# Attention on one TensorE: transposes as pairs of 64-row tiles, in phases of two chunks

### What does this kernel compute?

```python
xn = _layernorm(x)
q, k, val = proj(Wq), proj(Wk), proj(Wv)          # each (4, 16, 2048, 16)
R_hat = (1 + exp(v)) / (1 + exp(v - w * abs(i - j)))
scores = relu(einsum('bhqd,bhkd->bhqk', q, k)) * R_hat[None]
scores = where(causal, -inf, scores)
attn = softmax(scores / sqrt(16), axis=-1)
ctx = einsum('bhqk,bhkd->bhqd', attn, val)
x = x + (ctx @ Wo + bo) + _L0_ffn_ref(xn, ...)
```

### Which lines change?

Chunks are transposed in pairs. Each 128x128 block is transposed as two tiles of 64 rows (partitions 0 to 63 and 64 to 127), each against its own 64x64 piece of the identity, and each into a bank of its own: bank 0 gets the first 64 query columns of all eight blocks of the pair, bank 1 the other 64. `probs` holds the two halves side by side, and an output product reads its 128 columns as two pieces of 64. The output products come after every second chunk in place of every eighth, and all scores are made in four 32-column strips, between the transposes of a pair and the output products of the pair before. Folds and the context's transposes and projections move to the end of such a phase.

```diff
--- before.py
+++ after.py
@@ -568,7 +568,8 @@
 SM_SCALE = 1.0 / HD ** 0.5
 NU = B * H
 NTB = 3
-NPROB = 12
+NPAIR = 6
+HALF = P // 2
 NTOP = 32
 
 
@@ -590,7 +591,7 @@
         rows = [sb(f"rows{i}", [P, QUAD, (i + 1) * QUAD * P]) for i in range(NQ)]
         top = sb("row_max", [P, NTOP])
         unused = sb("unused", [P, NTOP])
-        probs = [sb(f"probs{i}", [P, CHUNK]) for i in range(NPROB)]
+        probs = [sb(f"probs{i}", [P, 2, CHUNK]) for i in range(NPAIR)]
         o_parts = [sb(f"o_parts{i}", [P, NQ, P]) for i in range(2)]
         o_t = [sb(f"o_t{i}", [P, QT, QW]) for i in range(2)]
         inv = sb("inv", [P, 2, QT])
@@ -650,25 +651,26 @@
 
         freed = [max([-1] + [row_free(x) for x in range(max(0, s - 8), s)]) for s in range(NS)]
 
-        BATCH, LAG_P, LAG_E, LAG_F = 8, 2, 1, 4
-        LEAD, T_SHARE = 84, 0.625
+        BATCH, LAG_P, LAG_E, LAG_F = 2, 2, 1, 4
+        LEAD = 92
         batch_after = {c: range(c - LAG_P - BATCH + 1, c - LAG_P + 1) for c in range(BATCH - 1 + LAG_P, NC, BATCH)}
         batch_after[NC - 1] = range(max(max(ks) for ks in batch_after.values()) + 1, NC) if NC - 1 not in batch_after else range(min(batch_after[NC - 1]), NC)
         output_at = {k: c for c, ks in batch_after.items() for k in ks}
+        boundary = lambda c: min(x for x in batch_after if x >= min(c, NC - 1))
         evac_after, fold_after, ctx_after, proj_after = {}, {}, {}, {}
         for u in range(NU):
             for half in range(2):
                 c = output_at[last_of_half[u, half]]
-                evac_after.setdefault(min(c + LAG_E, NC - 1), []).append((u, half))
-            fold_after.setdefault(min(c + LAG_F, NC - 1), []).append(u)
+                evac_after.setdefault(min((c + LAG_E) | 1, NC - 1), []).append((u, half))
+            fold_after.setdefault(boundary(c + LAG_F), []).append(u)
         evacs_before = {c: sum(output_at[last_of_half[u, half]] < c for u in range(NU) for half in range(2)) for c in batch_after}
         for b in range(B):
             for g in range(GB):
                 c = first_chunk[H * (b + 1) + 3 * g + 2] if b + 1 < B else NC
                 for d in range(DT):
-                    ctx_after.setdefault(min(c + 3 + 8 * d, NC - 1), []).append((b, g, d))
+                    ctx_after.setdefault(boundary(c + 3 + 8 * d), []).append((b, g, d))
                 for half in range(2):
-                    proj_after.setdefault(min(c + 19 + 8 * half, NC - 1), []).append((b, g, half))
+                    proj_after.setdefault(boundary(c + 19 + 8 * half), []).append((b, g, half))
 
         made, made_at = 0, {}
         def next_slots(c, progress):
@@ -677,14 +679,12 @@
             while made < NS and (key_blocks[made] <= progress + LEAD or c == NC - 1) and (made < 2 or row_free(made - 2) <= c):
                 made += 1
             return range(first, made)
-        slots_first, slots_after, slots_between = next_slots(-1, 0), {}, {}
+        slots_first, slots_between = next_slots(-1, 0), {}
         outputs = 0
         for c in range(NC):
-            slots_after[c] = next_slots(c, QUAD * (T_SHARE * (c + 1) + (1 - T_SHARE) * outputs))
             for k in batch_after.get(c, ()):
+                slots_between[k] = next_slots(c, QUAD * outputs)
                 outputs += 1
-                if k % 2 and k != batch_after[c][-1]:
-                    slots_between[k] = next_slots(c, QUAD * (T_SHARE * (c + 1) + (1 - T_SHARE) * outputs))
             made_at[c] = made
         assert made == NS
         norm_before, add_after = {}, {}
@@ -697,7 +697,8 @@
 
         ring, read_count = [], {}
         for c in range(NC):
-            ring.append(("chunk", c))
+            if c % 2:
+                ring += [("half", (c // 2, h)) for h in range(2)]
             if c < NC - 1:
                 ring += [("fold", u) for u in fold_after.get(c, ())]
                 ring += [("ctx", k) for k in ctx_after.get(c, ())]
@@ -801,10 +802,10 @@
                 act_e.wait_ge(t_psum, ring_at[kind, i] + 1)
                 nc.scalar.activation(dst, src, func, scale=scale).then_inc(t_read, 1)
 
-            def exponent(c):
-                if c >= NPROB:
-                    act_e.wait_ge(pv_done, c - NPROB + 1)
-                read("chunk", c, probs[c % NPROB][:], bank_of("chunk", c), ACT.Exp, SM_SCALE)
+            def exponent(j, h):
+                if j >= NPAIR:
+                    act_e.wait_ge(pv_done, 2 * (j - NPAIR) + 2)
+                read("half", (j, h), probs[j % NPAIR][:, h, :], bank_of("half", (j, h)), ACT.Exp, SM_SCALE)
 
             def accumulated(u, half):
                 q1, q0 = pairs[half]
@@ -828,8 +829,9 @@
                     act_e.wait_ge(t_psum, ring_at["proj", (n // GB if n % GB >= 2 else b - 1, (n - 2) % GB, 1)] + 1)
                 read("ctx", (b, g, d), ctxT[n % 2][:, d, :], bank_of("ctx", (b, g, d)), ACT.Copy)
 
-            for c in range(NC):
-                exponent(c)
+            for c in range(1, NC, 2):
+                for h in range(2):
+                    exponent(c // 2, h)
                 if c == NC - 1:
                     break
                 for u, half in evac_after.get(c, ()):
@@ -853,7 +855,7 @@
                 if s == first_slot[u]:
                     dve.wait_ge(factor_in[u % 2], 16 * (u // 2 + 1))
                 if row_free(s) > freed[s]:
-                    dve.wait_ge(t_psum, ring_at["chunk", row_free(s)] + 1)
+                    dve.wait_ge(t_psum, ring_at["half", (row_free(s) // 2, 1)] + 1)
                 if k0:
                     dve.wait_ge(scaled, s)
                 dve.wait_ge(s_psum, s + 1)
@@ -912,22 +914,21 @@
             mm = nc.tensor.matmul
             pe.wait_ge(consts, 2)
 
-            def scores(s, strips=1):
+            def scores(s):
                 n, k0, kn = slots[s]
                 u, q, r = tiles[n]
                 if s == first_slot[u]:
                     pe.wait_ge(qk_in[u % 2], 16 * LOADS * (u // 2 + 1))
                 if s >= 2:
                     pe.wait_ge(scaled, s - 1)
-                w = P // strips
                 for i, k in enumerate(range(k0, k0 + kn, G)):
                     wd = min(G, k0 + kn - k)
-                    for a in range(0, P, w):
+                    for a in range(0, P, QW):
                         at = (QUAD * q + r) * P + a
-                        last = mm(ps[a:a + w, 2 * (s % 2) + i, 0:wd], qx[u % 2][:, at:at + w], kx[u % 2][:, k:k + wd], start=True, stop=True)
+                        last = mm(ps[a:a + QW, 2 * (s % 2) + i, 0:wd], qx[u % 2][:, at:at + QW], kx[u % 2][:, k:k + wd], start=True, stop=True)
                 last.then_inc(s_psum, 1)
 
-            def transposed(c):
+            def wait_for_rows(c):
                 u, half, blocks = chunks[c]
                 for q in sorted({q for q, r, k in blocks}):
                     n = tile_at[u, q, QUAD - 1]
@@ -935,11 +936,26 @@
                         pe.wait_ge(row_done, n + 1)
                     if blocks[-1][2] >= QUAD * q:
                         pe.wait_ge(diag_done, n + 1)
-                wait_for_bank(pe, "chunk", c)
-                for q, r, k in blocks:
-                    at = strip(q, r) * P
-                    last = nc.tensor.transpose(bank_of("chunk", c)[:, at:at + P], rows[q][:, r, k * P:(k + 1) * P], ident[:])
-                last.then_inc(t_psum, 1)
+
+            def transposed(j):
+                for c in (2 * j, 2 * j + 1):
+                    wait_for_rows(c)
+                for h in range(2):
+                    wait_for_bank(pe, "half", (j, h))
+                last = {}
+                for c in (2 * j, 2 * j + 1):
+                    u, half, blocks = chunks[c]
+                    for q, r, k in blocks:
+                        at = (QUAD * (c % 2) + strip(q, r)) * HALF
+                        for h, own in enumerate((slice(0, HALF), slice(HALF, P))):
+                            last[h] = nc.tensor.transpose(bank_of("half", (j, h))[:, at:at + HALF], rows[q][own, r, k * P:(k + 1) * P], ident[own, own])
+                        if c % 2 and (q, r, k) == blocks[-1]:
+                            last[0].then_inc(t_psum, 1)
+                            last[1].then_inc(t_psum, 1)
+
+            def probs_of(c, a):
+                at = (QUAD * (c % 2) + a) * HALF
+                return probs[c // 2 % NPAIR][:, :, at:at + HALF]
 
             def output(c):
                 u, half, blocks = chunks[c]
@@ -947,10 +963,10 @@
                     pe.wait_ge(vx_done, u + 1)
                 if c == min(batch_after[output_at[c]]) and evacs_before[output_at[c]]:
                     pe.wait_ge(o_done, evacs_before[output_at[c]])
-                pe.wait_ge(t_read, read_count["chunk", c])
+                pe.wait_ge(t_read, read_count["half", (c // 2, 1)])
                 for q, r, k in blocks:
                     a = strip(q, r)
```

(11 more changed lines are left out.)

### What does the profiler show before the change?

One profiled execution on the slowest core, in us unless ns is written; L12 is line 12 of the kernel. 1 busy time (PEld: TensorE's weight loads), 2 busy tenths in 40 slices (PEclk: granted clock), 3 DMA queues, 4 the chain that ended last, 5 costly groups with the idle time before them and its releaser, 6 DMA issues. The chain is left out here.

```text
span 3846.4 us, 91300 instructions
## 1 busy us (share of the span) xinstructions
PE 3742.8 (97%) x36049; PEld 2621.6 (68%) x36049; DVE 2786.6 (72%) x5593; ACT 1637.7 (43%) x3138; POOL 843.2 (22%) x1486
## 2 busy tenths in 40 slices
PE   7999999999999999989999999999999999999999
PEld 3555555555555555568887788888888888788887
DVE  4444444444444444189999999999999999999996
ACT  3222222222222222046555555555555556555554
POOL 1333333333333333311111111111111111111110
PEclk9999999999999999989999999999999999999999
DMA  3111110111101110232222222223222223222221
GB/s 103 33 33 33 33 33 27 33 33 33 33 27 33 33 33 21 56 107 66 66 67 63 63 60 79 78 75 97 59 72 78 72 74 93 59 73 79 78 75 39
DMA packets 111180, 221.30 MB, mean 58 GB/s; under 512 B 8160, under 2 KB 85472, under 8 KB 102624
## 3 DMA queue, kind: packets, MB, share of 16 engines
q1 hardware_dynamic: 110816, 216.19, 19.2%
HBM read 165.70 MB, written 50.47 MB: 56 GB/s over the span
## 5 line engine op out<-in xcount | busy, mean ns | idle before, releaser
L802 ACT ACTIVATE probs<-ps_attn 128x512 f32<-128x512 f32 x2176 | 1183.8, 599 | 891.0 <-PE ps_attn L941 880.6
L941 PE MATMUL ps_attn<-ident,rows 128*128 128x128 f32 x8704 | 1165.1, 275 | 0.5
L941 PEld LDWEIGHTS ps_attn<-ident,rows 128*128 128x128 f32 x8704 | 986.6, 141 | 174.1 <-issue 59.4
L872 DVE TENSOR_SCALAR rows<-rows,row_max 128x1664 f32<-128x1664 f32 (+15 forms) x1024 | 801.4, 783 | 0.0
L795 POOL TENSOR_SCALAR_AFFINE_SELECT rows<-rows 128x128 f32<-128x128 f32 x1024 | 299.9, 293 | 1838.0 <-DVE rows L872 1838.0
L441 DVE TENSOR_TENSOR act<-ps,silu_w 128x512 f32<-128x512 f32 x256 | 175.2, 689 | 641.8 <-POOL silu_w L238 641.8
L953 PE MATMUL ps_attn<-probs,vx 128*32 128x128 f32 x17408 | 596.0, 274 | 0.0
L238 POOL TENSOR_TENSOR silu_w<-silu,weightT 128x512 f32<-128x512 f32 x256 | 338.5, 1322 | 1068.0 <-ACT silu L312 1067.2
L953 PEld LDWEIGHTS ps_attn<-probs,vx 128*32 128x32 f32 x17408 | 467.4, 110 | 116.6 <-issue 70.0
L863 DVE CUSTOM_DVE_ANT_0 rows<-ps_attn,early 128x1024 f32<-128x1024 f32 (+7 forms) x512 | 504.7, 986 | 29.9 <-PE ps_attn L927 24.1
L863 DVE CUSTOM_DVE_ANT_0 rows<-ps_attn,factor 128x1024 f32<-128x1024 f32 (+7 forms) x512 | 504.4, 985 | 17.4 <-PE ps_attn L927 12.0
(11 more groups left out here) (105 smaller groups left out, 2981.0 us busy)
## 6 DMA issues: line engine op xcount, KB each, us to landing
early<-table SPq DMA_DIRECT2D x32, 1024.0 KB, 19.2
factor<-table SPq DMA_DIRECT2D x32, 1024.0 KB, 19.2
q_parts<-early SPq DMA_DIRECT2D x96, 128.0 KB
k_parts<-early SPq DMA_DIRECT2D x96, 128.0 KB
early<-q_parts SPq DMA_DIRECT2D x32, 384.0 KB
early<-k_parts SPq DMA_DIRECT2D x64, 192.0 KB
qx<-q_parts SPq DMA_DIRECT2D x32, 384.0 KB
kx<-k_parts SPq DMA_DIRECT2D x64, 192.0 KB
```

Of the source, the lines that this page charges most:

```text
L802: nc.scalar.activation(dst, src, func, scale=scale).then_inc(t_read, 1)
L872: nc.vector.tensor_scalar(row, row, 0.0, top[:, s % NTOP:s % NTOP + 1], ALU.max, ALU.subtract).then_inc(row_done, 1)
L941: last = nc.tensor.transpose(bank_of("chunk", c)[:, at:at + P], rows[q][:, r, k * P:(k + 1) * P], ident[:])
```

### How fast was the old version?

| | |
|---|---|
| time, median of 3 | 3847.53 us |
| the profiled execution's own time, its span | 3848.17 us, 3846.4 us |
| PE (matmul) busy | 3742.8 us, 97% |
| PEld (weight load) busy | 2621.6 us, 68% |
| DVE busy | 2786.6 us, 72% |
| ACT busy | 1637.7 us, 43% |
| POOL busy | 843.2 us, 22% |
| mean granted TensorE clock | 0.996 of full speed |

### Did it help?

The kernel now needs 3.9% more time.

The changed kernel takes 3999.69 us (median of four runs, 3989.68 to 4004.27), the kernel before in the same session 3847.49 us: a ratio of 1.0392, interval 1.0372 to 1.0413, so it is slower by 152 us. The profiled execution took 4004.27 us.

What follows compares the result with a forecast made beforehand. VectorE was taken to bound the attention stage, with 60 us idle as the most to gain; a bit over half back, less the stricter order's cost, gave 35 us: 3847.5 - 35 = 3812 us, range 3792 to 3900.

Steps and rivals of the forecast that it cites:

- VectorE would set the pace alone: Attention stage: TensorE loses 230 us of demand net and falls below VectorE, whose 60 us idle is the most to gain.
- Two 64-row tiles do work at the same time: TensorE's transposes in the attention stage: each block costs half of 0.109 us, 475 us less over 8704 blocks.
- 816 more changes: TensorE's changes of tiling there and back, about 0.3 us each, once in two chunks instead of eight: 245 us more.
- the stricter order of phases: Attention stage: an unsized cost taken off the bit over half of VectorE's 60 us idle expected back, leaving 35 us.
- The way to the other side: TensorE's row tiles don't overlap, 816 changes paid in full: about 170 us more, 4020 us; slower by over 0.2%: 0.27.

### Why was the prediction wrong?

The prediction was that VectorE would set the pace alone and that the kernel would gain 35 us, to 3812 us, in a range of 3792 to 3900. It took 3999.69 us, 152 us more than before.

What the change does to TensorE's demand was foreseen in the main. Two 64-row tiles do work at the same time: a block costs 0.064 us in place of 0.109, 392 us less over 8704 blocks (475 us were predicted), and with the tiles alone undone the kernel took 4195.11 us, 195 us more. By the Trainium skill, "TensorE: Matmul & The Clock Gate", Part 3 (packing small matmuls), small matmuls on different tiles of the array run at the same time; the trace agrees, at 1.7 times for two. Changes of tiling cost time in each phase (the transposes of two chunks, scores, and the output products of the two chunks before), as predicted: weight loads stand idle 0.20 us at a change. By the Trainium skill, "TensorEngine Tiling (Array Packing)", Tiling Modes, a change of mode drains the engine; the 0.20 us agree. The prediction put 816 more changes at 245 us. With the 64-row tiles undone and the copy of the accumulator moved, so that the transposes are those of before, TensorE was busy 201 us longer in the stage than before, for the changes and the rest of the new order together; a kernel with one more change each way in a phase took 127 us more, part of it waits for ScalarE. All phases without a wait add up to about 1970 us of TensorE, an estimate, against VectorE's 2065 us of work.

The step that failed is the next one: that an engine with slack no longer costs anything (VectorE alone sets the pace), and that "the stricter order of phases" could be set off against a small part of VectorE's idle time. VectorE's waits for scores rose instead, from 33 to 181 us. TensorE can be only two score slots (pieces of up to 1024 keys, one buffer each) ahead of VectorE, so a pause longer than VectorE's work on those slots (0.3 to 1.2 us each, and the subtractions between) starves VectorE, whatever TensorE's average. Three kinds of pauses came, none of them in the sum:

1. The main cause: ScalarE's copy of the accumulator out of its PSUM bank. With output products after every eighth chunk the copy was hidden behind transposes and scores. Now the output products of the next half unit come one phase after the last, and the copy stands in ScalarE's order behind the two exponents of that phase. TensorE waited for it 126 times, 159 us in all, in a row that the profile partly calls "issue". With the copy moved ahead of the exponents, nothing else changed, these waits were gone and the kernel took 3910.22 us: 90 of the 152 us. This could have been read from the diff: the lag of the copy is set to an odd chunk, which is two chunks behind its output products, while the products that need the bank stand at that same chunk.

2. Instructions that come late. Twice as many transposes and scores in strips bring the matmuls in the stage from 30933 to 45140. TensorE paused in the middle of runs that wait for nothing, for up to 2.3 us in the changed kernel and up to 3.9 us with the copy moved. There, all 36 of these pauses began 2 to 11 us after the issue of the 1024 KB load of the factor, and in 24 of them a packet of the instruction queue was under way. With that load cut into eight pieces, issued one after the other, the changed kernel took 3970.87 us, 29 us less, and the kernel with the copy moved 3884.57 in place of 3910.22 us; in the latter the matmuls' "issue" waits fell from 62 to 2 us. That the load in one piece causes the pauses is shown by the edit; that they are late instructions is inferred from their place, the packets and this edit.

3. The clock. Slack of TensorE means waits for VectorE, and behind two of them (about 1.6 and 1.05 us, or 0.8 and 1.05) the granted clock fell to half for 3.4 us or more, in which eight strip scores take 1.04 us in place of 0.61, just when VectorE works on short tiles. The changed kernel had 22 such drops, the one with the copy moved and the load cut 37, the kernel before none in the attention ahead of its end. With the copy moved and the load cut 36 us of the loss are left. VectorE's idle time in the stage, its last 50 us left out, is then 95 us against 57 before, and 60 of the 95 lie in or up to 1.5 us behind a drop of the clock. Within this one trace 14 units (a sequence and head each) have the two waits without a drop, and 13 of them take 32.7 us; the 36 units with a drop take 34.3 us in the mean, 58 us more in all. So the drops are worth more than the 36 us that are left; without them the kernel would take about 3827 us, an estimate, 3884.57 less 58, which is on the side of the time before that was predicted. This is a comparison of units inside one execution; no run took the drops away.

The way to the other side that the prediction named, 4020 us because the row tiles don't overlap, has nearly the right time and the wrong cause: they overlap. That 4000 us lies so near to it is chance.

### What carries over to other kernels?

When a change makes a co-limiting engine faster, look for the longest single pause of that engine, not its average: with two buffers between producer and consumer, whatever a pause exceeds the buffers' work by, the consumer idles. When work in batches is cut into smaller phases, check for each copy-out that was hidden by the batch where it now stands in its engine's order; moving one copy ahead of two exponents was worth 90 us here. And give an engine's slack a price: TensorE that waits may lose its clock (about 1.6 us for each drop here), and more, smaller instructions need more of the instruction queue while large loads are under way.

### What did the runs show of the hardware that was not expected?

- Two pauses of TensorE, mostly of 1.61 and 1.05 us, with 0.7 us of work between them, were followed by 3.4 us or more at half clock in 36 units of one trace, and by full clock in 14 others of the same trace. The kernel with 1088 changes of tiling more, in which TensorE waited 56 us for VectorE in place of 107, had 7 drops in place of 30, and was slower all the same.
- A 1024 KB load in one piece went with pauses of TensorE of 0.3 to 3.9 us at 39 to 41 matmuls and weight loads a microsecond. At 29 to 31 a microsecond (the kernel before, and the one with the early copy and no row tiles) no matmul of the stage has a wait for "issue", although in the kernel before, too, 138 instruction packets were moved within 19 us of the issue of such a load. By the Trainium skill, "Runtime: NRT & Kernel Launch", Terms, an engine's instruction memory is refilled in blocks of 16 KiB; the profile after has 376 packets and 6.16 MB on its instruction queue, 16.4 KB each, which agrees.
